# Normalising the next round's rows first in each half of the four short attentions

## Chip, cores and metric

The kernel runs on 1 core of one Trainium2 chip. The metric is the device time of one execution in microseconds (us). TensorE (PE), VectorE (DVE), ScalarE (ACT), GpSimd (POOL) and the DMA queue of SyncE (SP) each work through their own list of instructions in order, and meet at semaphores.

## What is computed

A two-layer perceiver on `x` of 32 batches, 64 rows and 128 columns, with a context of 1601 rows a batch. Each layer is a cross attention, a second mixer and a mixture of experts, each added to `x`:

```python
x = x + _L0_xattn_ref(_layernorm(x, axis=-1), ctx_1024, ctx_1024, ...)   # causal, so 64 context rows
x = x + _L0_attn_ref(_layernorm(x, axis=-1), ...)                        # state space block
x = x + _L0_ffn_ref(_layernorm(x, axis=-1), ...)                         # attention + 8 experts, top 2
x = x + _L1_xattn_ref(_layernorm(x, axis=-1), ctx_1024, ctx_1024, ...)   # all 1601 context rows
x = x + _L1_attn_ref(_layernorm(x, axis=-1), ...)                        # rotary, ALiBi
x = x + _L1_ffn_ref(_layernorm(x, axis=-1), ...)                         # latent attention + 4 experts, top 1
```

Everything is float32, with 16 heads of 8. Four of the stages are short attentions, over 64 or 32 keys: the first cross attention (its causal mask leaves 64 context rows), the attention within `_L0_ffn_ref` (over the 32 batches of a position), `_L1_attn_ref`, and the attention within `_L1_ffn_ref`.

## The kernel before

`build` runs eight phases one behind the other. The four short attentions are all made by `attention_phase` (line 57) and are called in the trace xattn (also the name of the long cross attention, from 407 us on), ffn0a, attn and ffn1a. In the trace they lie at about 0 to 105, 180 to 270, 1285 to 1400 and 1403 to 1520 us. The rest of the time is the state space phase, two expert phases and the long cross attention (430 to 1285 us), none of which calls anything that is changed.

An attention phase works on 16 tiles of 128 rows. Four tiles are in flight in four slots; slots 0 and 1 are group 0, slots 2 and 3 group 1 (`GS` = 2, `GROUPS` = 2, `ROUNDS` = 4). The steps of the two groups are interleaved by a list written out by hand: `half(back, b, front, f)` yields the steps of one half round, in which the `front` group goes from its projections to its exponentials and the `back` group goes from its probabilities to its output. `order()` gives a prologue and then `half(0, i, 1, i)` and `half(1, i, 0, i + 1)` for each of the 4 rounds, eight halves in all. Each engine's block walks the same list through `in_order` and issues its own part of each step, so the list sets the order on every engine. A step that an engine has no part in costs it nothing. A step whose round is past the last is left out: "normalise" with `b + 1` exists in six of the eight halves.

The steps that matter, and who works in them:

- "stats" (`front`, `f + 1`): DVE takes the mean and variance of the next tiles (L504, L507); then POOL makes `rstd` (`deviations`, L366 to L372).
- "normalise" (`back`, `b + 1`): DVE alone. It waits for `rstd_ready`, `hT_in_psum` and `kept`, and writes `h` (L523); with `second_norm` (ffn0a and ffn1a) it writes `hn` (L521) and then `h`, for each of the two slots. So it is 2 instructions in xattn and attn and 4 in ffn0a and ffn1a.
- "project" (`front`): PE makes queries, keys and values (L653 to L666). It waits for `out_ready` of the tile that had the slot before.
- "keep" (`front`): copies of `x` and `h` for the residual, on POOL in ffn0a (L353, L354) and attn (L356), on ACT in xattn and ffn1a.
- "split" (`front`): queries and keys out of PSUM, by ACT (L446, L448) or, with rotary embedding (attn, ffn1a), by DVE in six instructions a slot (L556 to L562); values by DVE into `v_bd` (L566); and POOL spreads the keys into `k_bd` (L392, 1.9 us a slot).
- "turn_probs", "weigh" (`back`): PE transposes the probabilities and multiplies by values (L713, L724); ACT copies between; DVE divides (L581, L583).
- "turn" (`back`, `b + 1`): PE transposes the normalised rows (L622; waits for `hn_ready`); ACT copies them to `hT`, which the next half's projections read.
- "bias" and "scores" (`front`): PE writes the mask (L688, or L685 and L686), waiting for `v_ready`, `k_ready` and `q_ready`, and adds the scores (L696), waiting for `k_spread` of each slot; DVE takes the maxima (L575). In ffn1a "latent" (`back`, `b + 1`), PE's L630, stands between the two.
- "out" (`back`): PE's output projection (L737), and DVE adds the residual (L600, or L596 and L598), which sets `out_ready`.

Of the kernel before, what the change touches and what calls it, by code (L numbers as in the profile page):

```python
# [56 lines left out]
def attention_phase(nc, block, retired, side, before, dr, name, *, x_in, outs, L=S, by_position=False, second_norm=None, gamma=None, beta=None,  # L57
# [17 lines left out]
    with ExitStack() as st:  # L75
# [154 lines left out]

        def half(back, b, front, f):
            yield "project", front, f
            yield "keep", front, f
            yield "load", front, f + 1
            yield "split", front, f
            yield "turn_probs", back, b
            yield "normalise", back, b + 1
            yield "weigh", back, b  # L240
            yield "turn", back, b + 1
            yield "bias", front, f
            yield "latent", back, b + 1
            yield "scores", front, f
            yield "stats", front, f + 1
            yield "norm_latent", back, b + 1
            yield "turn_att", back, b
            yield "turn_latent", back, b + 1
            yield "shift0", front, f
            yield "out", back, b  # L250
            yield "shift1", front, f

        def order():
            for g in groups:
                yield "load", g, 0
            for g in groups:
                yield "stats", g, 0
            for name_, g in (("normalise", 0), ("turn", 0), ("latent", 0), ("normalise", 1), ("norm_latent", 0), ("turn_latent", 0),
                             ("project", 0), ("keep", 0), ("load", None), ("split", 0), ("turn", 1), ("latent", 1), ("norm_latent", 1),
                             ("bias", 0), ("scores", 0), ("turn_latent", 1), ("stats", None), ("shift0", 0), ("shift1", 0)):  # L260
                yield (name_, g, 0) if g is not None else (name_, 0, 1)
            for i in range(ROUNDS):
                yield from half(0, i, 1, i)
                yield from half(1, i, 0, i + 1)
# [2245 lines left out]
```

## Time and profile before

| | |
|---|---|
| Median of 3 runs | 1657.76 us (1656.93 to 1660.97) |
| The profiled execution | 1658.02 us |
| Its span, first to last instruction | 1656.2 us |
| PE busy | 1546.8 us, 93% of the span |
| DVE, ACT, POOL busy | 1126.8, 967.6, 599.0 us |
| Mean granted TensorE clock | 0.971 of full |

In the rows of instructions below, the first number is the start in us from the span's start and the second the time from that start to the end of the group; then engine, line, operation, output <- inputs, shape, and how many were merged ("x2"). The bracket is the idle time of the engine just before, and what ended it. PEld is TensorE's weight load, which overlaps PE.

### The profile page before, as it was taken

Reading aid. Unit: us, or ns where it says so; the run is one execution under the profiler, and the core shown is the slowest. Engines: PE = TensorE matmul, PEld = TensorE weight load, DVE = VectorE, ACT = ScalarE, POOL = GpSimd, SP = SyncE. Lnnn points to the kernel's source line nnn. Section 1 sums busy time; section 2 is a strip of 40 time slices with the busy share of each in tenths; the row PEclk is TensorE's granted clock in tenths of the full one; section 3 lists DMA queues with packets and bytes.
Section 4 is the critical chain, followed back from the end, with each engine's and each line's share of the span. In section 5 each row is a group of like instructions: output and inputs, shape, how many; then the busy total and the mean of one; then the engine's idle time right before and its main releaser. Section 6 shows DMA issues by size and latency. Waiting matters only on the chain.

```text
span 1656.2 us, 47057 instructions
## 1 busy us (share of the span) xinstructions
PE 1546.8 (93%) x16867; PEld 1244.1 (75%) x16882; DVE 1126.8 (68%) x2684; ACT 967.6 (58%) x1894; POOL 599.0 (36%) x611
## 2 busy tenths in 40 slices
PE   7989678998899999999999999999999898898998
PEld 5655565676488888888888888888887676676676
DVE  5666475565677877778787777877775676786444
ACT  3545354333477777777777777777776233454432
POOL 3431464114453443534434343342531443442000
PEclk9989898999899999999999999999999899998999
DMA  1120113003345545455454544545443001013000
GB/s 47 34 75 1 41 38 99 20 23 107 83 114 130 133 125 142 112 130 126 124 134 124 133 119 124 134 124 137 114 107 88 16 21 47 17 30 99 20 21 18
DMA packets 101201, 137.82 MB, mean 83 GB/s; under 512 B 26552, under 2 KB 70841, under 8 KB 100598
## 3 DMA queue, kind: packets, MB, share of 16 engines
q1 hardware_dynamic: 100100, 136.10, 31.9%
q8 instruction: 60, 0.98, 0.3%
q10 hardware_dynamic: 1010, 0.48, 0.1%
q14 instruction: 31, 0.25, 0.1%
HBM read 46.97 MB, written 10.49 MB: 35 GB/s over the span
## 4 chain that ended last, share of the span: by engine, by line
PE 84%; DVE 9%; ACT 2%; issue 2%; SPq 1%; DMA 1%; POOL 0%; POOLq 0%; DVEq 0%; ACTq 0%
PE xattn_ps_o L2259 12%; PE xattn_ps_b L2244 12%; PE xattn_ring L2221 12%; PE xattn_ring L2209 5%; PE xattn_ring L2205 5%; PE ffn1m_y_ps L1114 4%; PE ffn0m_y_ps L1114 4%; PE ffn0m_hid_ps L1104 3%; PE ffn1m_hid_ps L1104 3%; DVE xattn_part_max L2103 2%; DVE attn_nmax L575 1%; PE attn_ps L724 1%; PE ffn1a_ps L724 1%; PE xattn_ps L724 1%; PE ssm_pj L1481 1%
## 5 line engine op out<-in xcount | busy, mean ns | idle before, releaser
L2103 DVE TENSOR_REDUCE xattn_part_max<-xattn_ring 128x1 f32<-128x400 f32 (+1 forms) x1024 | 518.5, 568 | 171.9 <-PE xattn_ring L2221 163.7
L2010 ACT ACTIVATE xattn_expo<-xattn_ps_b 128x512 f32<-128x512 f32 (+1 forms) x832 | 443.0, 604 | 86.3 <-PE xattn_ps_b L2244 83.6
L2244 PE MATMUL xattn_ps_b<-xattn_q_block,xattn_k_block 104*128 104x256 f32 (+1 forms) x1664 | 345.2, 301 | 2.5 <-DVE xattn_q_block L2115 1.5
L2221 PE MATMUL xattn_ring<-xattn_k_hi,xattn_q_bd_r 128*128 128x400 f32 (+1 forms) x1024 | 321.4, 374 | 3.1 <-DVE xattn_part_max L2103 3.1
L2244 PEld LDWEIGHTS xattn_ps_b<-xattn_q_block,xattn_k_block 104*128 104x128 f32 (+1 forms) x1664 | 281.6, 186 | 40.6 <-issue 13.6
L1920 POOL TENSOR_TENSOR xattn_k_lo<-xattn_k_full,xattn_k_hi 128x400 fp32r<-128x400 f32 (+1 forms) x128 | 133.9, 1046 | 483.4 <-ACT xattn_k_full L1982 478.6
L2259 PE MATMUL xattn_ps_o<-xattn_expo,xattn_v 128*32 128x128 f32 x6656 | 208.3, 274 | 0.0
L2259 PEld LDWEIGHTS xattn_ps_o<-xattn_expo,xattn_v 128*32 128x32 f32 x6656 | 173.9, 110 | 25.0 <-issue 18.3
L2221 PEld LDWEIGHTS xattn_ring<-xattn_k_hi,xattn_q_bd_r 128*128 128x128 f32 x1024 | 171.4, 190 | 24.5 <-issue 15.4
L2209 PE MATMUL xattn_ring<-xattn_w_kv,xattn_c 128*128 128x128 f32 (+1 forms) x832 | 114.3, 276 | 0.0
L2209 PEld LDWEIGHTS xattn_ring<-xattn_w_kv,xattn_c 128*128 128x128 f32 (+1 forms) x832 | 105.3, 188 | 10.7 <-issue 0.9
L2205 PE MATMUL xattn_ring<-xattn_c,xattn_w_kv 128*128 128x400 f32 (+1 forms) x256 | 107.7, 502 | 0.0
L1978 ACT ACTIVATE xattn_k_hi<-xattn_ring,xattn_cols 128x400 fp32r<-128x400 f32 (+1 forms) x128 | 76.5, 598 | 46.5 <-PE xattn_ring L2205 46.3
L1994 ACT ACTIVATE xattn_v<-xattn_ring 128x512 f32<-128x512 f32 (+1 forms) x128 | 66.2, 517 | 35.1 <-PE xattn_ring L2209 32.0
L2122 DVE RECIPROCAL xattn_r_sb<-xattn_ring 128x256 f32<-128x256 f32 x32 | 56.3, 1758 | 32.8 <-PE xattn_ring L2266 32.8
L1982 ACT ACTIVATE xattn_k_full<-xattn_ring,xattn_cols 128x400 f32<-128x400 f32 (+1 forms) x128 | 76.0, 594 | 0.0
L1114 PEld LDWEIGHTS ffn1m_y_ps<-ffn1m_w,ffn1m_hid 128*128 128x128 f32 x512 | 57.9, 192 | 6.6 <-issue 5.0
L1114 PEld LDWEIGHTS ffn0m_y_ps<-ffn0m_w,ffn0m_hid 128*128 128x128 f32 x512 | 57.9, 192 | 6.3 <-issue 4.8
L1114 PE MATMUL ffn1m_y_ps<-ffn1m_w,ffn1m_hid 128*128 128x128 f32 x512 | 59.4, 276 | 3.4 <-ACT ffn1m_hid L946 3.4
L1114 PE MATMUL ffn0m_y_ps<-ffn0m_w,ffn0m_hid 128*128 128x128 f32 x512 | 59.4, 276 | 3.0 <-ACT ffn0m_hid L946 3.0
L1912 POOL TENSOR_TENSOR xattn_q_block<-xattn_q_top,xattn_block_mask 64x1024 fp32r<-64x1024 f32 x32 | 60.4, 1888 | 4.8 <-PE xattn_ps_b L2244 4.5
L1912 POOL TENSOR_TENSOR xattn_q_block<-xattn_q_rest,xattn_block_mask 32x1024 fp32r<-32x1024 f32 x32 | 60.4, 1889 | 1.9
(435 smaller groups left out, 2530.5 us busy)
## 6 DMA issues: line engine op xcount, KB each, us to landing
xattn_k_block<-xattn_k_hi SPq DMA_DIRECT2D x256, 100.1 KB, 2.2
xattn_k_block<-xattn_k_hi SPq DMA_DIRECT2D x256, 100.0 KB, 2.2
xattn_c<-ctxT SPq DMA_DIRECT2D x31, 800.5 KB, 4.1
xattn_k_block<-xattn_k_lo SPq DMA_DIRECT2D x128, 100.1 KB, 2.2
xattn_k_block<-xattn_k_lo SPq DMA_DIRECT2D x128, 100.0 KB, 2.2
ffn0m_w<-moe_w SPq DMA_DIRECT2D x2, 1024.0 KB, 6.6
ffn1m_w<-moe_w SPq DMA_DIRECT2D x2, 1024.0 KB, 8.5
xattn_x<-x SPq DMA_DIRECT2D x16, 64.0 KB, 2.1
```

What stands on the lines that cost most here:

```text
L1104: nc.tensor.matmul(hid_ps[:, n % HB], w1_s[:, n], hT[:], start=True, stop=True).then_inc(hid_in_psum, 1)
L1114: m = nc.tensor.matmul(yf[:, e * P:(e + 1) * P], hid[:, n, t * P:(t + 1) * P], w2_s[:, n], start=k == 0, stop=k == BE - 1, skip_group_chec ...
L1912: return nc.gpsimd.tensor_tensor(dst[rows].rearrange("p (k h q) -> p k h q", k=BLOCKS, h=hb), src.unsqueeze(2).broadcast_to([n, BLOCKS, hb ...
L1920: nc.gpsimd.tensor_tensor(k_lo[:, a:a + w], k_full[:, c % 2, 0:w], k_hi[:, a:a + w].bitcast(F32), ALU.subtract).then_inc(k_lo_ready, 1)
L1978: nc.scalar.activation(k_hi[:, a:a + w], src[:, 0:w], ACT.Identity, bias=col("L1_xattn_bk")).then_inc(k_ready, 1)
L2010: nc.scalar.activation(expo[n % EXPOS][0:kn, half * 512:half * 512 + 512], ps_b[0:kn, h % SCORES], ACT.Exp).then_inc(exp_ready, 1)
L2103: nc.vector.tensor_reduce(part_max[:, j, c:c + 1], src[:, 0:CK[c][1]], AX.X, ALU.max).then_inc(first_max, 1)
L2205: nc.tensor.matmul(dst[:, 0:w], w_kv[:, 0], c_t[par][:, a:a + w], start=True, stop=True).then_inc(k_in_psum, 1)
L2209: m = nc.tensor.matmul(dst[0:kn, t * P:(t + 1) * P], c_t[par][:, k0:k0 + kn], w_kv[:, 1], start=True, stop=True, skip_group_check=True)
L2221: nc.tensor.matmul(dst[:, 0:w], q_bd_r[par][:, j * Q:(j + 1) * Q], k_hi[:, a:a + w], start=True, stop=True).then_inc(first_in_psum, 1)
L2244: m = nc.tensor.matmul(ps_b[0:kn, h % SCORES, blk % 2 * BC:(blk % 2 + 1) * BC], k_block[par][:, blk, k0:k0 + kn], q_block[par][:, blk * BC ...
L2259: m = nc.tensor.matmul(ps_o[g * VW:(g + 1) * VW, s2 * Q:(s2 + 1) * Q], v_t[par][0:kn, n, j], expo[n % EXPOS][0:kn, j * Q:(j + 1) * Q], sta ...
```

## The change

`half` yields "normalise" of the back group's next round as its first step, where it stood between "turn_probs" and "weigh". One blank line comes in as well, so every line below is one number higher after the change.

```diff
         def half(back, b, front, f):
+            yield "normalise", back, b + 1
             yield "project", front, f
             yield "keep", front, f
             yield "load", front, f + 1
             yield "split", front, f
             yield "turn_probs", back, b
-            yield "normalise", back, b + 1
             yield "weigh", back, b
             yield "turn", back, b + 1
             yield "bias", front, f
```

Only DVE has a part in "normalise", so the lists of PE, ACT, POOL and SP stay as they are. On DVE, "project", "keep", "load" and "turn_probs" are empty, so the two or four instructions move past one step, "split".

DVE in ffn0a, one of the six halves, before: from the end of one half ("out") to the next "weigh".

```order
184 L598 TENSOR_TENSOR ffn0a_yb<-ffn0a_ya,ffn0a_x_kept 128x128
185 L566 TENSOR_TENSOR ffn0a_v_bd<-ffn0a_ps,ffn0a_v_mask 128x16x32 x2
186 L521 TENSOR_SCALAR ffn0a_hn<-ffn0a_x,ffn0a_mv,ffn0a_rstd 128x128
187 L523 TENSOR_SCALAR ffn0a_h<-ffn0a_x,ffn0a_mv,ffn0a_rstd 128x128
188 L521 TENSOR_SCALAR ffn0a_hn<-ffn0a_x,ffn0a_mv,ffn0a_rstd 128x128
189 L523 TENSOR_SCALAR ffn0a_h<-ffn0a_x,ffn0a_mv,ffn0a_rstd 128x128
190 L581 RECIPROCAL ffn0a_rden<-ffn0a_ps 128x16
```

The same place after:

```order
184 L599 TENSOR_TENSOR ffn0a_yb<-ffn0a_ya,ffn0a_x_kept 128x128
185 L522 TENSOR_SCALAR ffn0a_hn<-ffn0a_x,ffn0a_mv,ffn0a_rstd 128x128
186 L524 TENSOR_SCALAR ffn0a_h<-ffn0a_x,ffn0a_mv,ffn0a_rstd 128x128
187 L522 TENSOR_SCALAR ffn0a_hn<-ffn0a_x,ffn0a_mv,ffn0a_rstd 128x128
188 L524 TENSOR_SCALAR ffn0a_h<-ffn0a_x,ffn0a_mv,ffn0a_rstd 128x128
189 L567 TENSOR_TENSOR ffn0a_v_bd<-ffn0a_ps,ffn0a_v_mask 128x16x32 x2
190 L582 RECIPROCAL ffn0a_rden<-ffn0a_ps 128x16
```

The four instructions now stand ahead of the two value copies. In ffn1a they pass the twelve rotary instructions as well.

## Rows read from the trace of the kernel before

**Rows 1.** Waits of PE, 190 to 257 us (ffn0a): total us, times, longest.

```profile
PE ffn0a_ps L622 <- DVE ffn0a_hn L521: 7.7, 7, 1.8
```

**Rows 2.** Instructions in order of time, PE, one half of ffn0a.

```profile
216.20 0.46 PE L653 MATMUL ffn0a_ps<-ffn0a_hT,ffn0a_w_in 128*128 128x128 f32 x2 [0.65 <-DVE ffn0a_yb L598]
...
220.33 0.96 PE L724 MATMUL ffn0a_ps<-ffn0a_v_bd,ffn0a_probsT 128*32 128x36 f32 x64 [0.25 <-ACT ffn0a_probsT L475]
221.22 0.33 PE L622 MATMUL ffn0a_ps<-ffn0a_ident,ffn0a_hn 128*128 128x128 f32 x1
222.66 0.33 PE L622 MATMUL ffn0a_ps<-ffn0a_ident,ffn0a_hn 128*128 128x128 f32 x1 [1.12 <-DVE ffn0a_hn L521]
...
223.36 1.09 PE L696 MATMUL ffn0a_ps<-ffn0a_k_bd,ffn0a_qT 64*32 64x256 f32 x32
```

**Rows 3.** The same half of ffn0a, DVE and POOL.

```profile
216.20 1.02 POOL L372 TENSOR_TENSOR ffn0a_rstd<-ffn0a_var_eps,ffn0a_norm_c 128x4 f32<-128x4 f32 x1
...
218.45 1.49 DVE L566 TENSOR_TENSOR ffn0a_v_bd<-ffn0a_ps,ffn0a_v_mask 128x512 f32<-128x512 f32 x2 [1.86 <-PE ffn0a_ps L666]
218.49 3.78 POOL L392 TENSOR_TENSOR ffn0a_k_bd<-ffn0a_kT,ffn0a_head_mask 128x1024 f32<-128x1024 f32 x2
...
219.85 0.63 DVE L521 TENSOR_SCALAR ffn0a_hn<-ffn0a_x,ffn0a_mv,ffn0a_rstd 128x128 f32<-128x128 f32 x1
...
220.41 1.95 DVE L523 TENSOR_SCALAR ffn0a_h<-ffn0a_x,ffn0a_mv,ffn0a_rstd 128x128 f32<-128x128 f32 x1
```

**Rows 4.** The first half of ffn0a that normalises: PE's turns and POOL's keys.

```profile
199.57 0.33 PE L622 MATMUL ffn0a_ps<-ffn0a_ident,ffn0a_hn 128*128 128x128 f32 x1 [0.29 <-DVE ffn0a_hn L521]
201.69 0.33 PE L622 MATMUL ffn0a_ps<-ffn0a_ident,ffn0a_hn 128*128 128x128 f32 x1 [1.79 <-DVE ffn0a_hn L521]
```

```profile
197.53 3.77 POOL L392 TENSOR_TENSOR ffn0a_k_bd<-ffn0a_kT,ffn0a_head_mask 128x1024 f32<-128x1024 f32 x2
```

**Rows 5.** The prologue of ffn0a: DVE's normalising and POOL's "keep" side by side.

```profile
185.20 0.47 DVE L521 TENSOR_SCALAR ffn0a_hn<-ffn0a_x,ffn0a_mv,ffn0a_rstd 128x128 f32<-128x128 f32 x1 [0.43 <-POOL ffn0a_rstd L372]
...
186.25 0.33 DVE L523 TENSOR_SCALAR ffn0a_h<-ffn0a_x,ffn0a_mv,ffn0a_rstd 128x128 f32<-128x128 f32 x1
```

```profile
185.13 0.45 POOL L353 TENSOR_TENSOR ffn0a_h_kept<-ffn0a_h,ffn0a_bias_wide 128x128 f32<-128x128 f32 x1
...
186.19 0.29 POOL L354 COPY ffn0a_x_kept<-ffn0a_x 128x128 f32<-128x128 f32 x1
```

**Rows 6.** The seventh half of ffn0a, with nothing to normalise or turn, PE.

```profile
257.94 0.46 PE L653 MATMUL ffn0a_ps<-ffn0a_hT,ffn0a_w_in 128*128 128x128 f32 x2 [0.35 <-DVE ffn0a_yb L598]
...
263.64 1.09 PE L696 MATMUL ffn0a_ps<-ffn0a_k_bd,ffn0a_qT 64*32 64x256 f32 x32
```

**Rows 7.** One half of ffn1a and the start of the next, all engines.

```profile
1454.20 0.74 DVE L566 TENSOR_TENSOR ffn1a_v_bd<-ffn1a_ps,ffn1a_v_mask 128x256 f32<-128x256 f32 x2
...
1456.45 0.59 PE L622 MATMUL ffn1a_ps<-ffn1a_ident,ffn1a_hn 128*128 128x128 f32 x2
...
1457.09 0.81 PE L688 MATMUL ffn1a_ps<-ffn1a_mask,ffn1a_ident_b 128*128 128x512 bf16 x3
...
1463.03 1.01 POOL L372 TENSOR_TENSOR ffn1a_rstd<-ffn1a_var_eps,ffn1a_norm_c 128x4 f32<-128x4 f32 x1
...
1464.16 0.29 DVE L556 TENSOR_TENSOR ffn1a_kT<-ffn1a_ps,ffn1a_table 128x128 f32<-128x128 f32 x1 [0.73 <-PE ffn1a_ps L657]
```

**Rows 8.** One half of attn and the start of the next, all engines.

```profile
1334.70 1.53 DVE L523 TENSOR_SCALAR attn_h<-attn_x,attn_mv,attn_rstd 128x128 f32<-128x128 f32 x2
...
1336.29 0.44 PE L622 MATMUL attn_ps<-attn_ident,attn_h 128*128 128x128 f32 x2
...
1343.68 0.87 POOL L356 TENSOR_TENSOR attn_x_kept<-attn_x,attn_bias_wide 128x128 f32<-128x128 f32 x2
```

**Rows 9.** One half of xattn, POOL and DVE.

```profile
66.65 0.70 POOL L372 TENSOR_TENSOR xattn_rstd<-xattn_var_eps,xattn_norm_c 128x2 f32<-128x2 f32 x1
...
68.48 0.76 DVE L566 TENSOR_TENSOR xattn_v_bd<-xattn_ps,xattn_v_mask 128x256 f32<-128x256 f32 x2 [1.77 <-PE xattn_ps L663]
```

## The prediction

> **What bounds the kernel now.** I read the chain of waits first: PE carries most of it in every stage, so the question in each short attention is where PE stands still, and for whom. Next the waits of PE, attention by attention. In ffn0a the longest entry is the one the change can touch: "turn" (L622) waits for the normalised rows 7 times for 7.7 us together [rows 1]. In xattn and attn no such wait is listed within the halves, and in ffn1a none either, though its two turns are a little spread [rows 7]. Last, the instructions in order of time within one half.
>
> There PE finishes "weigh" and makes the first turn at 221.22, then stands until 222.66, when the second slot's `hn` is there; mask and scores (L696, 223.36) follow in PE's order [rows 2]. Behind the scores come maxima, residual and the next projections: this is the loop that sets the pace. Why `hn` is late is in DVE's and POOL's rows: the value copies run 218.45 to 219.94, then the first `hn` takes 0.63 us and the first `h` 1.95 us, and `h` ends at 222.36, just behind POOL's second `k_bd` (218.49 + 3.78 = 222.27) [rows 3]. The same instruction takes 0.33 us where no `k_bd` runs [rows 5]. So in this trace a normalising instruction that meets a `k_bd` stands until it has ended, while the value copies, which read PSUM, run beside it. The Trainium skill has this as a rule ("SBUF — State Buffer", section "SBUF: two separate sides"): VectorE in a two-port mode or with two SBUF inputs and GpSimd share a port pair that is locked for a whole instruction. By that rule, the rows agree.
>
> **What is removed, ffn0a.** The four instructions now stand right behind the residual, ahead of both `k_bd`. They can start when `rstd` is there, 216.20 + 1.02 = 217.22; DVE idled then, for it waited 1.86 us for PE's values until 218.45 [rows 3]. Beside them POOL now runs "keep". The prologue has just this meeting: `rstd` there, four normalising instructions beside four "keep" instructions, from 185.20 to 186.58, 1.38 us; the last of them starts 0.2 us before POOL is past "keep" (186.48) [rows 5]. Moved here: 217.25 to 218.63. The value copies start at about 218.6, 0.15 later, and end at 220.1. The mask needs them at about 221.5, so that is covered by "weigh". With all rows ready at 218.6, the second turn follows the first directly. Two turns without a wait take 0.44 us, against 0.33 for one [rows 8, 2]; I take 0.15 from start to start. The gap was 222.66 - 221.22 = 1.44, so 1.29 goes.
>
> What is next late? Scores would start at 223.36 - 1.29 = 222.07, slot 1's half of them (16 of 32 in 1.09 us) at 222.6. Its `k_bd` is there at 222.27, 0.3 us ahead, so the whole 1.29 counts. A control is in the trace: the seventh half has neither normalising nor turning, and takes 263.64 - 257.94 = 5.70 us from projections to scores [rows 6], against 223.36 - 216.20 = 7.16 [rows 2]. The 1.46 between them is the gap and the turns' own time, so nothing else holds the scores there. Rows 1 count 7 waits, two of them in the first half; the other five halves are alike: 5 x 1.29 = 6.4 us.
>
> The first half has more to give and a nearer bound. The first turn waited 0.29 and the second started 2.12 us behind it [rows 4]: 2.26 by the same sum. But `k_bd` of slot 1 ends at 197.53 + 3.77 = 201.30 [rows 4], and slot 1's scores, which started 0.7 + 0.55 us behind the second turn (222.66 to 223.36, and half of 1.09 [rows 2]), that is at 202.94, can come no earlier than 201.4. I take 1.55.
>
> **ffn1a.** Its two turns take 0.59 instead of attn's 0.44 [rows 7, 8], since the second `hn` is just late: 0.15 a half, six halves, a little less in the first, 0.8 us. The cost is on the other side. `rstd` comes at 1463.03 + 1.01 = 1464.04, and the rotary products started at 1464.16 [rows 7]: here DVE was not idle. POOL has no "keep" here, so four instructions at up to 0.33 [rows 5] put them off by at most 1.25 us. The value copies, at the end of "split", were done at 1454.94 and the mask started at 1457.09 [rows 7]: 2.15 us of cover, the weight load and the earlier turn taken off some 1.7. The keys move by the same 1.25 and are wanted still later, by the scores. So 0.
>
> **attn.** PE's turns do not wait (0.44 for two) [rows 8]: nothing to gain. The two `h` meet two "keep" (0.87 us from 1343.68) [rows 8], so "split" moves by at most 0.9. Before, the two `h` of 1.53 us lay between the value copies and the turn, with the mask right behind [rows 8]; they are gone from there, and this is the cover: 1.5 against 0.9. So 0.
>
> **xattn.** `rstd` is there at 67.35 and DVE waited for PE until 68.48 [rows 9]; two instructions of 0.33 fit in. PE's turn does not wait for them. 0.
>
> On POOL, SP and ACT nothing moves. DVE's new wait for `rstd` has the "split" of the front group queued behind it, and behind that PE's mask; the figures above are its price. Loads and stores move with the halves.
>
> **Sum.** 6.4 + 1.55 + 0.8 = 8.75 us. The profiled execution took 1658.02 us, 0.26 above the median: 1658.02 - 8.75 = 1649.3 us, and about 1649 as a median. Both ends of the unknowns: the gap closed wholly in all halves, 5 x 1.44 + 2.26 + 0.9 = 10.4 (1647.6); the rivals give the other end.
>
> **Rival 1: the last of the four falls behind `k_bd`.** The last `h` would start at 218.3 and `k_bd` starts at 218.49 [rows 3, 5], a margin of 0.2. If it is missed, `h` ends at 220.4, the value copies at 221.9, and the mask waits for them by 0.45: 5 x 0.45 and 0.7 in the first half are lost, 2.95 us, 1652.2. For it: the narrow margin. Against it: the prologue.
>
> **Rival 2: POOL stands for DVE.** In the prologue "keep" kept its pace (185.13 to 186.48) beside DVE [rows 5]. The Trainium skill's rule (same page and section) has whoever starts first block the other, either way. As a mechanism here: each of the four, at 0.33, holds POOL once, "keep" and both `k_bd` slip by 1.3, slot 1's `k_bd` comes at 223.6 and its scores at 223.6 instead of 223.9. 0.3 is left in each of six halves, 1.8 + 0.8 = 2.6 us, 1655.4: no difference that a measurement can tell.
>
> **Rival 3, slower: "split" comes late in the rotary phases.** Place: attn and ffn1a, 12 halves, PE's mask waiting for `v_bd`. DVE stands at its new wait with the rotary work behind it. Up to 1.7 us of delay in ffn1a and 1.5 in attn cost nothing; beyond that each us costs 12. It needs `rstd` another 0.5 to 1 us late to begin, and about 1.1 us beyond the cover in every half to eat the gain and show as slower; at 1.5 us beyond it, 12 x 1.5 - 8.75 = 9 us, 1667. For it: DVE has no slack at that point in ffn1a [rows 7]. Against it: POOL is idle before `rstd`, and the cover is longer than all four instructions.
>
> **Chances.** Forecast 0.72 (own range 1647.5 to 1651.5), rival 1 0.12, rival 2 0.12, rival 3 0.04. About 0.3% (5 us) is what a measurement of this kernel can tell from no change: faster needs less than 1652.8. The forecast and most of rival 1 are faster, the rest of it and rival 2 the same: faster 0.81, same 0.15, slower 0.04. The range leaves out rival 3 and most of rival 2: 1646.8 to 1654.0.
>
> **What would show it.** In ffn0a PE's wait for `hn` is gone from the six halves; `hn` and `h` take 0.33 to 0.48 us, none near 1.9; five of the halves are shorter by 1.3 us each; `k_bd` still starts 2.3 us behind `rstd`'s start. In ffn1a two turns take 0.44 us and the rotary products start about 1 us after the projections' first results. In xattn and attn the length of a half is unchanged. It would be wrong if the mask (L689 then) waited for `v_bd`, if "keep" were longer than 0.46, or if an `h` still met a `k_bd`.

## The result: 1646.1 us, ratio 0.993

| | before | after |
|---|---|---|
| Median of 5 runs | 1657.76 us (1656.87 to 1660.97) | 1646.12 us (1644.89 to 1648.53) |
| Ratio, 95% interval | | 0.9928 [0.9915, 0.9941] |
| Profiled execution, its span | 1658.02, 1656.2 us | 1647.14, 1645.3 us |
| DVE busy | 1126.8 us | 1096.3 us |

The change makes the kernel faster by 11.6 us (9.8 to 14.1 by the interval). The forecast was 1649.3, its range 1646.8 to 1654.0: the sign and the places were right, the time lies 0.7 us below the range. A second comparison of the same two kernels gave 0.9942 [0.9925, 0.9958] (run e4_after_again), so that the two intervals share 9.8 to 12.4 us.

In ffn0a, the waits of PE. The entry of [rows 1], 7.7 us for the normalised rows, is gone; one wait of 0.7 us for the keys has come in its place (190 to 250 us; columns: total us, times, longest):

```profile
PE ffn0a_ps L654 <- DVE ffn0a_yb L599: 3.6, 6, 0.7
PE ffn0a_ps L725 <- ACT ffn0a_probsT L476: 1.6, 6, 0.3
PE ffn0a_ps L697 <- POOL ffn0a_k_bd L393: 0.7, 1, 0.7
```

The instructions of PE in one half, as in [rows 2]:

```profile
217.07 0.96 PE L725 MATMUL ffn0a_ps<-ffn0a_v_bd,ffn0a_probsT 128*32 128x36 f32 x64 [0.25 <-ACT ffn0a_probsT L476]
217.96 0.44 PE L623 MATMUL ffn0a_ps<-ffn0a_ident,ffn0a_hn 128*128 128x128 f32 x2
218.23 0.60 PE L689 MATMUL ffn0a_ps<-ffn0a_mask,ffn0a_ident_b 128*128 128x256 bf16 x4
218.76 1.09 PE L697 MATMUL ffn0a_ps<-ffn0a_k_bd,ffn0a_qT 64*32 64x256 f32 x32
```

The two turns stand in one row of 0.44 us, and the scores follow 0.80 us behind the first turn, where it was 223.36 - 221.22 = 2.14 in [rows 2]: 1.34 us less. Why is in the rows of DVE and POOL in the same half, which answer to [rows 3]:

```profile
214.00 0.48 DVE L522 TENSOR_SCALAR ffn0a_hn<-ffn0a_x,ffn0a_mv,ffn0a_rstd 128x128 f32<-128x128 f32 x1 [0.66 <-POOL ffn0a_rstd L373]
214.39 0.34 DVE L524 TENSOR_SCALAR ffn0a_h<-ffn0a_x,ffn0a_mv,ffn0a_rstd 128x128 f32<-128x128 f32 x1
214.65 0.48 DVE L522 TENSOR_SCALAR ffn0a_hn<-ffn0a_x,ffn0a_mv,ffn0a_rstd 128x128 f32<-128x128 f32 x1
215.05 0.34 DVE L524 TENSOR_SCALAR ffn0a_h<-ffn0a_x,ffn0a_mv,ffn0a_rstd 128x128 f32<-128x128 f32 x1
215.31 1.37 DVE L567 TENSOR_TENSOR ffn0a_v_bd<-ffn0a_ps,ffn0a_v_mask 128x512 f32<-128x512 f32 x2
```

```profile
213.94 0.45 POOL L354 TENSOR_TENSOR ffn0a_h_kept<-ffn0a_h,ffn0a_bias_wide 128x128 f32<-128x128 f32 x1
...
214.58 0.46 POOL L354 TENSOR_TENSOR ffn0a_h_kept<-ffn0a_h,ffn0a_bias_wide 128x128 f32<-128x128 f32 x1
...
215.24 3.78 POOL L393 TENSOR_TENSOR ffn0a_k_bd<-ffn0a_kT,ffn0a_head_mask 128x1024 f32<-128x1024 f32 x2
```

The four normalising instructions run beside "keep", 214.00 to 215.39, 1.39 us as in the prologue [rows 5]. The last `h` starts at 215.05, 0.19 ahead of the first `k_bd`, and none of the four takes longer than 0.48 us, where one `h` took 1.95. POOL's copies take 0.45 and 0.46, and `k_bd` 3.78 as before: POOL pays nothing. DVE pays 0.14 us on each `hn`, 0.48 instead of 0.34.

The table below is worked out from the starts of the scores (L696, then L697): "ffn0a" is from its first to its last scores, and so on; "long" is from the last store that ffn0m issues to attn's first scores and holds the long cross attention.

```
kernel              xattn  ffn0a   long    attn   ffn1a   span
before              82.97  71.72  892.87  94.21   91.73  1656.2
after               82.96  63.39  890.64  94.20   90.92  1645.3
e1_ffn0a_only       82.95  63.39  890.74  94.17   91.71  1648.0
e2_others_only      82.96  71.72  892.28  94.21   90.90  1655.1
e3_before_again     82.96  73.71  890.21  94.20   91.73  1656.4
e4_after_again      82.95  63.38  893.98  94.19   90.91  1648.2
e5_narrow_before    82.95  66.66  890.85  94.18   90.96  1649.0
e6_narrow_after     82.95  63.36  890.83  94.17   90.90  1646.2
e7_extra_rotary     82.95  63.36  892.95  97.33   98.77  1657.4
e8_stats_early      80.52  62.72  889.19  91.93   87.81  1635.1
e9_first_half       82.97  71.10  896.73  94.20   91.72  1658.9
e10_but_first       82.97  65.03  891.87  94.19   91.72  1647.4
e11_before_third    82.95  73.91  890.29  94.21   91.71  1657.0
e12_before_fourth   82.97  71.73  892.23  94.20   91.72  1655.5
```

The four attentions give 0.01 + 8.33 + 0.01 + 0.82 = 9.17 us of the 10.9 between the two spans. The other 1.7 us lie outside them: the long stage is 2.2 us shorter, the start ahead of the first scores 0.3, and the stretch from ffn0a's last scores to ffn0m's last store is 0.6 us longer.

### The profile page after: what moved, and what is told of

Same layout as the page of the kernel before. It is cut to its first block, busy times and chain, and to the rows that moved or that the text cites. A ratio compares the mean times of both kernels' runs of the same rounds, so it can differ in the third digit from the quotient of the medians.

```text
span 1645.3 us, 47057 instructions
## 1 busy us (share of the span) xinstructions
PE 1541.1 (94%) x16867; PEld 1240.3 (75%) x16882; DVE 1096.3 (67%) x2684; ACT 966.2 (59%) x1894; POOL 598.5 (36%) x611
## 4 chain that ended last, share of the span: by engine, by line
PE 85%; DVE 8%; ACT 2%; issue 2%; DMA 1%; POOL 1%; SPq 0%; POOLq 0%; DVEq 0%; ACTq 0%
PE xattn_ps_o L2260 12%; PE xattn_ps_b L2245 12%; PE xattn_ring L2222 12%; PE xattn_ring L2210 5%; PE xattn_ring L2206 5%; PE ffn1m_y_ps L1115 4%; PE ffn0m_y_ps L1115 4%; PE ffn0m_hid_ps L1105 4%; PE ffn1m_hid_ps L1105 3%; DVE xattn_part_max L2104 2%; DVE attn_nmax L576 1%; PE xattn_ps L725 1%; PE ffn1a_ps L725 1%; PE attn_ps L725 1%; PE ssm_pj L1482 1%
```

## Experiments

**Which part gives the time, and how repeatable it is.** The move was made in ffn0a alone, then in the other three alone, and both kernels were run once more.

```diff
         def half(back, b, front, f):
+            if name in ('ffn0a',):
+                yield "normalise", back, b + 1
             yield "project", front, f
...
-            yield "normalise", back, b + 1
+            if name not in ('ffn0a',):
+                yield "normalise", back, b + 1
```

> The step is moved in ffn0a alone. Theory 1 (the gap before ffn0a's second turn is the gain; the 2 to 3 us beyond what the stages show are spread between executions): the stage ffn0a, from its first to its last scores, takes 63.4 us instead of 71.7, and the whole is about 8.3 us faster than before, 1649.4 us, ratio 0.995. Theory 2 (the change also makes a stage faster that it does not touch): the whole is 10.5 to 11 us faster, and the long cross attention, from ffn0m's last store to attn's first scores, again takes about 890.6 instead of 892.9 us.

> The step is moved in xattn, attn and ffn1a and stays in ffn0a. Theory 1: 0.8 us faster than before, all of it in ffn1a, 1657 us, ratio 0.9995, no difference that can be measured; the three stages take 82.97, 94.2 and 90.9 us from first to last scores. Theory 2, if the rest comes from these phases: 3 to 3.5 us faster, ratio 0.998.

> The kernel before, unchanged, for a second trace. Theory 1: stages that the change does not touch differ from the first trace by as much as they differed between before and after: the long cross attention by 1 to 3 us, the start and the state space phase by 0.3 to 0.5, and where they do the granted clock differs with them. Theory 2: the long cross attention takes 892.9 us again, within 0.3. The ratio is 1.000 within 0.002 under both.

> The changed kernel, unchanged, for a second trace and a second ratio on the same chip as the others. Theory 1: 9.1 us faster, ratio 0.9945 (0.9928 to 0.995 within its interval), and the untouched stages differ from the first trace of after by 1 to 3 us. Theory 2: 11 to 12 us faster, ratio 0.993, with the long cross attention at 890.6 us within 0.3.

Measured: e1_ffn0a_only 1649.89 us (1649.21 to 1650.90), ratio 0.9957 [0.9941, 0.9972]; e2_others_only (the same edit with the names of the other three) 1656.89, 1.0000 [0.9986, 1.0014]; e3_before_again 1660.51 (1655.36 to 1662.63), 1.0011 [0.9997, 1.0025]; e4_after_again 1647.63 (1645.88 to 1650.01), 0.9942 [0.9925, 0.9958]. In the table the parts add up: 8.33 us in ffn0a with e1, 0.82 in ffn1a with e2, nothing in xattn and attn. The 0.82 of e2 is too little for its ratio to show. e1's long stage took 890.74 us, the number that theory 2 had named, but e3's, with the old order, took 890.21: a short long stage comes without the move, too. The two runs of unchanged kernels showed more: e3's ffn0a took 2.0 us longer than before's, which is the granted clock, and e4's long stage 3.3 us longer than after's, which is in part the clock and in part a wait for a DMA (both below).

**Is it the meeting with `k_bd`?** In e5_narrow_before the order is that of before, but from the second round on `k_bd` writes one head of eight (the keys of the other heads are stale, so the scores are not the reference's). e6_narrow_after has the same edit in the order of after.

```diff
+                    hs = 1 if i else HR
                     nc.gpsimd.tensor_tensor(
-                        k_bd[s][:], kT[s][:].rearrange("p (b k) -> p b k", b=NB).unsqueeze(2).broadcast_to([P, NB, HR, L]),
-                        head_mask[:].unsqueeze(1).unsqueeze(3).broadcast_to([P, NB, HR, L]), ALU.mult).then_inc(k_spread, 1)
+                        k_bd[s][:, :, 0:hs], kT[s][:].rearrange("p (b k) -> p b k", b=NB).unsqueeze(2).broadcast_to([P, NB, hs, L]),
+                        head_mask[:, 0:hs].unsqueeze(1).unsqueeze(3).broadcast_to([P, NB, hs, L]), ALU.mult).then_inc(k_spread, 1)
```

> The order of before; from the second round on POOL spreads only the first of the 8 heads of a half into its keys, so its instruction takes some 0.3 us instead of 1.9 and the scores of those rounds are not the reference's. No instruction is moved. Port theory (a normalising instruction stands because POOL's long key instruction runs): in ffn0a the first h and both hn take at most 0.5 us from the third half on, the second turn follows the first in 0.17 us, five halves shorten by 1.35 us, ffn0a takes about 65.0 us from first to last scores instead of 71.7, ffn1a 91.0 to 91.1, xattn and attn stay. Rival (it is the place in DVE's order that costs, not POOL): ffn0a stays within 1 us of 71.7.

> The changed order with the same short key instruction from the second round on (scores not the reference's). Port theory: what the move gains is only that the meeting is avoided, so nothing is left to gain: ffn0a 63.4 us, ffn1a 90.9, attn 94.2, xattn 83.0, each within 0.2. Rival (the keys themselves are on the path behind the move): ffn0a below 62.5.

Measured: e5 1646.48 us, ratio 0.994 [0.9921, 0.996]; e6 1648.05, 0.9953 [0.9933, 0.9973]. Instructions of DVE, POOL and PE in one half of e5, in the old order:

```profile
219.00 1.49 DVE L567 TENSOR_TENSOR ffn0a_v_bd<-ffn0a_ps,ffn0a_v_mask 128x512 f32<-128x512 f32 x2 [1.86 <-PE ffn0a_ps L667]
220.41 0.34 DVE L522 TENSOR_SCALAR ffn0a_hn<-ffn0a_x,ffn0a_mv,ffn0a_rstd 128x128 f32<-128x128 f32 x1
...
221.18 0.34 DVE L524 TENSOR_SCALAR ffn0a_h<-ffn0a_x,ffn0a_mv,ffn0a_rstd 128x128 f32<-128x128 f32 x1
```

```profile
219.04 0.77 POOL L393 TENSOR_TENSOR ffn0a_k_bd<-ffn0a_kT,ffn0a_head_mask 128x128 f32<-128x128 f32 x2
```

```profile
221.77 0.44 PE L623 MATMUL ffn0a_ps<-ffn0a_ident,ffn0a_hn 128*128 128x128 f32 x2
```

With the order untouched and only POOL's instruction short, 0.77 us for two instead of 3.78, each normalising instruction takes 0.34 and the turns stand together. The value copies still take 1.49 for two. So DVE's 1.95 us were POOL's `k_bd`, not its own work. ffn1a took 90.96 us, as in after, so its gain is the same meeting. ffn0a took 66.66 us where 65.0 were expected: the first half keeps its full `k_bd` in this edit, and in this execution it met a clock fall that made the first two halves 1.7 us longer. In e6 all four attentions are as in after: once the normalising has gone from beside `k_bd`, a shorter `k_bd` is worth nothing there.

**Rival 3: how much cover do the rotary phases have?** e7_extra_rotary is after with four more instructions a slot ahead of each normalising in attn and ffn1a, which write a spare tile that nothing reads.

```diff
+                    for n in range(4 if rope and i else 0):
+                        nc.vector.tensor_scalar(spare[:, at, n], x_t[s][:], mv[g][:, at, 0:1], rstd[g][:, 0, at:at + 1],
+                                                ALU.subtract, ALU.mult)
```

> The changed kernel with 4 more instructions a slot, the same tensor_scalar into a spare tile, ahead of each normalising in attn and ffn1a from the second round on: 8 a half, at 0.25 us from start to start 2.0 us more in front of the rotary products. In the trace of after the value copies end 1.4 us ahead of the mask in attn and 1.0 us ahead in ffn1a. Cover theory: a half loses 2.0 less that cover, 0.6 us in attn and 1.0 in ffn1a, six halves each: attn 97.8, ffn1a 96.9, whole 9.6 us above after. Rival (the keys on POOL, not the values, are next late, 2 us ahead of slot 1's scores): 0 to 0.3 us a half. Rival (all is on the path): 2.0 us a half, 24 us.

Measured: 1660.48 us (1655.59 to 1666.07), ratio 1.0021 [1.0006, 1.0036]. attn is 3.13 us longer (3.6 expected), ffn1a 7.85 (6.0 expected). A wait of PE in ffn1a, 1400 to 1495 us, which after doesn't have:

```profile
PE ffn1a_ps L693 <- DVE ffn1a_v_bd L571: 4.4, 5, 1.4
```

What comes late is the values for the mask, as rival 3 said. An undisturbed half of ffn1a gets 0.9 us longer (14.2 us), which would be 5.6 in six. The excess is in the first half, 1.6 us longer, with the longest of these waits (1.4 us), and in two halves of 15.0 us around a stretch with a granted clock of 0.83 (1462 to 1472 us), where the scores took 2.75 us instead of the 1.95 of its other halves. The cover is real and it ends: eight more instructions a half eat more than the change's whole gain.

**A version that goes further.** In after, DVE waits in ffn0a six times for `rstd`, 5.0 us, of which POOL can make nothing earlier, since "stats" stands behind "scores". e8_stats_early is after with "stats" ahead of "scores".

```diff
             yield "latent", back, b + 1
-            yield "scores", front, f
             yield "stats", front, f + 1
+            yield "scores", front, f
```

> The changed kernel with the step of means and variances of the front group's next rows put ahead of its scores instead of behind them. DVE stands idle there 0.6 to 2.7 us before the maxima; behind them the 0.78 us stand between the maxima and the residual on which PE's next projections wait. Cover theory: PE's wait for the residual goes, 0.66 us a half in ffn0a, 0.5 in ffn1a, 0.2 in attn and xattn: 3.6 + 2.5 + 1.0 + 1.1 = 8 us faster than after at most, 1639 us; rstd is then ready before a half begins and the rotary products come no later than before the change. Rival (the loads of the next rows have not landed, or the latent statistics on POOL are put off): a stage gets longer, xattn or ffn1a, and the sum is within 2 us of after.

Measured: 1636.93 us (1633.99 to 1637.15), ratio to before 0.9876 [0.9857, 0.9894]. It is the fastest of all, and its four attentions are 8.5 us shorter than those of after. That gain is in xattn (2.4), attn (2.3) and ffn1a (3.1); ffn0a gives 0.7 instead of the 3.6 expected. DVE's waits in its ffn0a and one half of DVE and POOL show why:

```profile
DVE ffn0a_hn L522 <- POOL ffn0a_rstd L373: 1.7, 1, 1.7
...
DVE ffn0a_ya L597 <- PE ffn0a_ps L738: 1.4, 6, 0.4
```

```profile
220.46 0.33 DVE L522 TENSOR_SCALAR ffn0a_hn<-ffn0a_x,ffn0a_mv,ffn0a_rstd 128x128 f32<-128x128 f32 x1
220.72 1.93 DVE L524 TENSOR_SCALAR ffn0a_h<-ffn0a_x,ffn0a_mv,ffn0a_rstd 128x128 f32<-128x128 f32 x1
222.57 1.28 DVE L567 TENSOR_TENSOR ffn0a_v_bd<-ffn0a_ps,ffn0a_v_mask 128x512 f32<-128x512 f32 x2
```

```profile
220.65 3.78 POOL L393 TENSOR_TENSOR ffn0a_k_bd<-ffn0a_kT,ffn0a_head_mask 128x1024 f32<-128x1024 f32 x2
```

The wait for `rstd` went from six to one, but the residual then waits for PE's output projection (L738). And here is rival 1's meeting: "keep" now starts only behind the residual, in step with the four, and the last `h` starts 0.07 us behind `k_bd` and stands for 1.93 us. It costs nothing that PE sees: no wait for `v_bd` is listed. So the meeting as such is real, and what it costs depends on how much time is left to the mask.

**The rest of the difference: the granted clock.** A fall is here a stretch at half of TensorE's full speed. e3 and e5 had one in the first normalising half of ffn0a, right behind PE's stand of 1.8 us ahead of the second turn. The first half was changed alone, then all halves but the first, and before was profiled twice more.

```diff
+            first = name == "ffn0a" and (back == 0 and b == 0)
+            if first:
+                yield "normalise", back, b + 1
             yield "project", front, f
...
-            yield "normalise", back, b + 1
+            if not first:
+                yield "normalise", back, b + 1
```

> One part alone: only in ffn0a's first normalising half is the normalising moved to the beginning; the six later halves and the other three attentions stay as before. Theory A (the matrix clock's fall in this stage follows TensorE's stand of 1.8 us ahead of the first half's second turn): the half gives its 1.55 us, ffn0a 71.72 - 1.55 = 70.2 us, and the clock granted at 200 to 210 us stays at 1.00, so that no execution shows the 73.7 of the kernel before; median 1657.2 - 1.55 - about 1 = 1654.7. Theory B (the clock falls there whatever TensorE did before): 70.2 us where it doesn't fall, about 72.2 where it does, and the median 1655.7.

> The other part: in ffn0a all normalising halves but the first are moved, the first and the other three attentions stay as before. Both theories: six halves shorter by 1.35 us or a little less each (five of full size and the last one without a next round), ffn0a 71.72 - 6.8 = 64.9 us, halves of 9.17 us. Theory A (the clock's fall follows the stand of 1.8 us, which stays here): in about half of the executions the clock falls at 200 to 210 us and ffn0a takes about 66.8; median 1657.2 - 6.8 = 1650.4. Theory B: the same stage time, but then the fall is to be seen in executions without the stand too.

> The kernel before, unchanged, for another trace of its stages. Theory A: TensorE stands 1.8 us ahead of the second turn of ffn0a's first half as in every trace of this kernel, and in about half of the traces the clock granted at 200 to 210 us falls and ffn0a takes 73.7 instead of 71.7 us. Long middle stage between 889 and 894 us, as in the other runs. Theory B: no connection, the fall may come at any place of the stage.

> As the run ahead of it: the kernel before, unchanged, for a fourth trace of its stages. Theory A: either 71.7 us for ffn0a with the clock at 1.00 at 200 to 210 us, or 73.7 with a fall there. Theory B: a fall at another place of the stage, or none that follows the stand.

Measured: e9 1657.21 us (1655.14 to 1660.71), ratio 1.0005 [0.999, 1.002]; e10 (the same with the condition on `back` and `b` negated) 1649.34 (1645.78 to 1655.26), 0.9958 [0.9944, 0.9973]; e11 and e12 1658.83 and 1657.26, one run each. e10 is as expected: 71.72 - 65.03 = 6.69 us in ffn0a (6.8 expected), and the first half's part of e1's 8.33 is then 1.64 us. e9 alone showed 71.72 - 71.10 = 0.62 of it; the rows of e9 below say why. The turns of e11, in the half of [rows 4]:

```profile
202.29 0.47 PE L622 MATMUL ffn0a_ps<-ffn0a_ident,ffn0a_hn 128*128 128x128 f32 x1 [1.79 <-DVE ffn0a_hn L521]
202.55 1.06 PE L688 MATMUL ffn0a_ps<-ffn0a_mask,ffn0a_ident_b 128*128 128x256 bf16 x4
203.54 1.96 PE L696 MATMUL ffn0a_ps<-ffn0a_k_bd,ffn0a_qT 64*32 64x256 f32 x32
```

In e12, and in before itself, the same wait of 1.8 us is followed by a mask of 0.60 and scores of 1.09. So the half speed is seen in some executions and not in others. The same place in e9, one half later:

```profile
209.91 0.33 PE L626 MATMUL ffn0a_ps<-ffn0a_ident,ffn0a_hn 128*128 128x128 f32 x1 [1.11 <-DVE ffn0a_hn L525]
210.07 0.91 PE L692 MATMUL ffn0a_ps<-ffn0a_mask,ffn0a_ident_b 128*128 128x256 bf16 x4
210.91 1.96 PE L700 MATMUL ffn0a_ps<-ffn0a_k_bd,ffn0a_qT 64*32 64x256 f32 x32
```

Here the first half is mended (slot 1's scores start 9.45 us behind the stage's first scores, as in after), the clock stays at 1.00 to 210 us, and then it falls behind the second half's stand of 1.1 us. ffn0a is 71.10 instead of 70.2: 0.9 of the 1.55 us are given back. Theory A said that no execution would show such a fall. It is not the only one behind a stand of 1.1 us: e3 has a second fall, two halves later, and so has e11. The rows of e3:

```profile
224.19 0.33 PE L622 MATMUL ffn0a_ps<-ffn0a_ident,ffn0a_hn 128*128 128x128 f32 x1 [1.11 <-DVE ffn0a_hn L521]
224.35 0.60 PE L688 MATMUL ffn0a_ps<-ffn0a_mask,ffn0a_ident_b 128*128 128x256 bf16 x4
224.88 1.96 PE L696 MATMUL ffn0a_ps<-ffn0a_k_bd,ffn0a_qT 64*32 64x256 f32 x32
```

So theory A has to be widened to "a stand of 1.1 or 1.8 us in a half of ffn0a can be followed by one". In all, 3 of the 7 traces with the first half's 1.8 us stand show a fall there (e3, e5, e11), and none of the 7 without it; 3 of the 6 traces with stands of 1.1 us in all the later halves show one behind such a stand (e3, e9, e11); and none of the six traces in which every half is mended shows a fall in a normalising half of this stage. Theory B, a fall wherever it likes, isn't needed, but with these numbers it isn't excluded either.

The second place is in code that nobody touched. Granted clock of before by stretches of 10 us, at the end of ffn0m and the beginning of the long cross attention (the clock is the third number from the end; of 400 to 560 us these are all the stretches below 1.00):

```profile
400.00:410.00 10.00, 7.07 (x46) 5.54 (x44) 3.51 (x11) 6.02 (x13) 4.12 (x4) 0.95 0.27 73
410.00:420.00 10.00, 6.69 (x12) 2.71 (x12) 7.29 (x40) 2.24 (x4) 3.81 (x7) 0.54 0.63 121
420.00:430.00 10.00, 6.82 (x23) 3.52 (x22) 8.14 (x11) 4.13 (x7) 8.17 (x8) 0.97 0.69 160
430.00:440.00 10.00, 10.00 (x30) 5.10 (x29) 7.33 (x17) 5.03 (x8) 7.69 (x6) 0.86 0.43 128
...
450.00:460.00 10.00, 8.82 (x65) 7.71 (x65) 4.58 (x8) 5.63 (x11) 5.15 (x5) 0.66 0.00 0
```

The same of after:

```profile
400.00:410.00 10.00, 4.79 (x8) 2.08 (x9) 6.01 (x33) 1.28 (x2) 4.04 (x7) 0.58 0.72 146
410.00:420.00 10.00, 7.36 (x21) 3.12 (x19) 7.53 (x16) 4.70 (x7) 6.10 (x7) 0.91 0.68 160
...
440.00:450.00 10.00, 7.55 (x49) 6.31 (x53) 5.10 (x11) 5.87 (x11) 3.67 (x4) 0.83 0.00 0
```

The share missing to 1.00 times the length of a stretch is clock lost, in us at full speed: before 0.5 + 4.6 + 0.3 + 1.4 + 3.4 = 10.2 us, after 4.2 + 0.9 + 1.7 = 6.8. Worked out so for all traces, with the falls in ffn0a beside it:

```
kernel              200 to 240   400 to 560   together
before                 0.0         10.2         10.2
e2_others_only         0.0         10.2         10.2
e12_before_fourth      0.0         10.3         10.3
e3_before_again        5.1          6.8         11.9
e11_before_third       5.1          6.8         11.9
after                  0.0          6.8          6.8
e1_ffn0a_only          0.0          6.8          6.8
e6_narrow_after        0.0          6.8          6.8
e4_after_again         0.0          8.5          8.5
e7_extra_rotary        0.0         10.2         10.2
e8_stats_early         0.0          4.9          4.9
e10_but_first          0.0          6.8          6.8
e5_narrow_before       3.4          5.1          8.5
e9_first_half          1.7         11.9         13.6
```

The first five have ffn0a as in before and lose 10.9 us on the mean; the next five have it as in after (e7 differs only behind 1285 us) and lose 7.8. Neither group is uniform: e7, with the new order, loses as much in the long stage as before, and e3 and e11, with the old one, as little there as after.

The two extra falls of e3's ffn0a, 5.1 us lost, cost 2.0 us (73.71 - 71.72). For the whole kernel the record has more than single traces, since each execution's granted clock is on it. In the 73 executions of before that are recorded with it, the time grows by 0.55 us for each us of clock lost ((1 - granted clock) x time). They lose 46.3 us on the mean and take 1657.5 us; ten executions of after lose 42.8 and take 1647.3. Of the 10.2 us between the means, 3.5 x 0.55 = 1.9 go with the clock, and 8.2 (7.6 to 8.9, the executions drawn anew) are left to the change itself. Whether the move also brings the smaller loss of clock, or whether chance does, no run here shows.

The clock is not all that differs in the long stage. In three traces, e4, e9 and e10, PE stands there for a DMA that copies keys (1.6 to 1.9 us), and a fall follows at least once. PE in e4, and the second of these rows in after:

```profile
523.13 0.50 PE L2245 MATMUL xattn_ps_b<-xattn_q_block,xattn_k_block 104*128 104x256 f32 x2 [1.59 <-DMA xattn_k_block<-xattn_k_lo]
...
524.17 1.92 PE L2210 MATMUL xattn_ring<-xattn_w_kv,xattn_c 128*128 128x128 f32 x8
```

```profile
522.92 1.05 PE L2210 MATMUL xattn_ring<-xattn_w_kv,xattn_c 128*128 128x128 f32 x8
```

Between 515 and 531 us e4 falls 3.3 us behind after, one half of it in the stand and the other behind it, and that is its whole difference. e10 stands for 1.8 us at 522 us, e9 for 1.9 at 506 and for 1.7 at 536, the last without a fall behind it. e9's profiled execution is also the slowest of its ten (1660.71 us): its long stage took 896.73 us, 4 us more than in before, and hides what its first half gives. Its ratio, 1.0005 [0.999, 1.002], can hardly tell a gain of 1.6 us from none.

## Why the prediction was right, and where it was not

- **ffn0a, six halves.** Right. 5 x 1.29 and 1.55 made 7.95 us; measured 8.33 (e1 alone 8.33; e10 6.69 for the five, against 6.4). The halves went from 10.5 to 9.17, 1.35 each: the second turn is nearly hidden, and 0.80 us from the first turn to the scores is less than 0.15 + 0.70 of the sum. The half without normalising, the control in [rows 6], had named 1.46 as the most.
- **First half.** Right (8.33 - 6.69 = 1.64 us against 1.55), and bounded by what was named: slot 1's scores wait 0.7 us for `k_bd` at 201.08, where the sum had said 201.4 from a stage start that was 0.3 later.
- **ffn1a.** 0.82 measured against 0.8. The price on the other side was nothing, too: the rotary work starts 0.9 us later behind the residual than before, and PE doesn't see it.

DVE in one half of ffn1a after, which answers to [rows 7], and PE's mask there:

```profile
1453.58 0.35 DVE L522 TENSOR_SCALAR ffn1a_hn<-ffn1a_x,ffn1a_mv,ffn1a_rstd 128x128 f32<-128x128 f32 x1 [0.64 <-ACT ffn1a_x_kept L441]
...
1454.61 0.28 DVE L557 TENSOR_TENSOR ffn1a_kT<-ffn1a_ps,ffn1a_table 128x128 f32<-128x128 f32 x1
...
1458.07 0.74 DVE L567 TENSOR_TENSOR ffn1a_v_bd<-ffn1a_ps,ffn1a_v_mask 128x256 f32<-128x256 f32 x2
```

```profile
1459.39 0.44 PE L623 MATMUL ffn1a_ps<-ffn1a_ident,ffn1a_hn 128*128 128x128 f32 x2
1459.88 0.81 PE L689 MATMUL ffn1a_ps<-ffn1a_mask,ffn1a_ident_b 128*128 128x512 bf16 x3
```

The values end at 1458.81, and the mask starts at 1459.88: 1.07 us of cover are left, and the turns take 0.44 instead of 0.59.

- **attn and xattn.** 0.01 us each, against 0. In attn the two `h` met "keep" and took 0.89 us. "split" moved by only 0.4, since DVE had waited 1.1 us for PE at that point, and 1.3 us of cover were left (values 1324.92, mask 1326.23).
- **Rival 1** fell in this kernel: the last `h` kept its 0.19 us ahead of `k_bd`. Its meeting came in e8, where it cost PE nothing, since the value copies behind it were still in time. Its price of 0.45 a half rests on the place where the four would start, and wasn't tested.
- **Rival 2** fell: "keep" took 0.45 and 0.46 us beside DVE, and `k_bd` 3.78. The rule that I named from the Trainium skill ("SBUF — State Buffer", section "SBUF: two separate sides"), that whoever starts first blocks the other, is borne out here one way alone: DVE stands for POOL's long instruction (e5 against before). The other way doesn't show: "keep" takes 0.46 and 0.47 us in e5 with DVE idle, 0.45 and 0.46 beside DVE in after, and `k_bd`, which starts there 0.15 us before the last `h` has ended, takes its 3.78 us all the same.
- **Rival 3** did not come true, but its mechanism is the right one (e7).
- **The total** is where it went wrong, by 0.7 us beyond the range and 3.2 us from the forecast. The step that failed is the sum, 1658.02 - 8.75 = 1649.3: it took everything outside the four attentions as fixed, a term of nothing for which no reason is given, and it started from one execution. Between the two profiled executions that term was 1.7 us (10.9 - 9.17), with 2.2 us in the long stage. Over 73 and 10 executions it goes with the granted clock: 3.5 us less clock lost, 1.9 us of time. A smaller part is that the attentions' own terms, summed to 8.75, measured 9.17. With the clock's share taken out, 8.2 us (7.6 to 8.9) are left, and 8.75 lies within that: the mechanism and the terms hold, the total's range didn't. The measured 9.17 lies just above it. 0.6 us of it are lost again ahead of ffn0m's last store, but e3, with the old order, is 0.7 us longer than before there as well, and why stays open.
- **The range's low end**, 1646.8, lies 0.8 us below what closing each gap wholly would give (1647.6), and had no term for code that the change doesn't touch. The long stage alone runs from 889 to 893 us in eleven traces, and to 894 and 897 in two of the three where PE stands for the DMA. How far the range was missed is chance: the second comparison's median, 1647.63, lies within it.

## What to carry to other kernels

Where two engines stand for each other, an instruction that is moved from beside the long one to beside short ones pays off even if it passes others: look for the idle stretch ahead (here DVE's 1.86 us), and read the cover of whatever it is put in front of. Price the gap on the matrix engine from its start to its end, and check it against a turn of the same loop that lacks the step. Then widen the range by the spread of the untouched stages over several executions: in these runs falls of the clock and waits for a DMA came and went there by more than the terms of the sum were off.

## What the runs showed of the hardware

- One POOL instruction of 1.9 us holds a short instruction of DVE that reads and writes SBUF (0.33 us) for all of its length: 1.95 and 1.93 us. DVE's value copies, which read PSUM, take 0.69 us each beside it and 0.69 without it (e5), and POOL's own time doesn't change.
- A stand of TensorE of 1.8 us was followed by half speed (mask 1.06 instead of 0.60 us, scores 1.96 instead of 1.09) in 3 of 7 traces, stands of 1.1 us were in 3 of 6, and with the stands gone it came in none of six. A fall with 3.4 us of clock lost made the halves 1.3 to 1.7 us longer (e3, e11, e5), one with 1.7 us lost 0.7 to 1.0 (e3, e11, e9).
- The same kernel has its falls in other places from one execution to the next. Before and e12 lose 10.2 and 10.3 us between 400 and 560 us and nothing in ffn0a; e3 and e11, the same program, lose 6.8 there and 5.1 in ffn0a. What decides it, no run here shows.
- A wait of TensorE for a DMA that copies keys (1.6 to 1.9 us) came four times in 3 of 14 traces, in code that no edit touched, three times with half speed behind it and once without; in e4 the two together cost 3.3 us.
